# Inverse row sums widened by GpSimd and spread by two transposes, kv low halves on GpSimd, and new orders of issue

## The diff under test

Three things change. The reciprocals of a pair of heads are first repeated 64 times along the free dimension by a new GpSimd step (`inverse_wide`), and TensorE then spreads them with two 128-row transposes in place of four 64-column matmuls. `kv_lo` moves from VectorE to GpSimd. The orders of issue of all engines and the bank table are written anew; the projection weights' high and low halves are made in iteration 0 ahead of the batch's own work, and `hidden_scaled` runs in one iteration instead of two.

```diff
 def spread_inverse(b, k, pair):                      # TensorE
-    if at(b, 0) and pair == 0:
-        pe.wait_ge(sig.wmean_ready, 2)
-    pe.wait_ge(sig.rinv_ready, PAIRS * b + pair + 1)
-    if due(PAIRS * b + pair):
-        pe.wait_ge(sig.o_scaled, PAIRS * b + pair)
+    pe.wait_ge(sig.inverse_cols, PAIRS * b + pair + 1)
     for qt in range(TT):
-        for h in range(2):
-            mm = nc.tensor.matmul(pv_ps[DH * h:DH * h + DH, S + qt * P:S + (qt + 1) * P],
-                                  rinv[:, pair % 2, qt, h:h + 1].broadcast_to([P, DH]), identf[:, :], start=True, stop=True)
+        mm = nc.tensor.transpose(pv_ps[:, S + qt * P:S + (qt + 1) * P], inverse[:, qt * P:(qt + 1) * P], identf[:, :])
     mm.then_inc(sig.inverse_psum, 1)
...
 def sums_inverse(b, k, pair):                        # VectorE
     dve.wait_ge(sig.exp_done, 2 * (UNITS * b + 2 * pair + 2))
+    if due(PAIRS * b + pair - 1):
+        dve.wait_ge(sig.inverse_cols, PAIRS * b + pair - 1)
...
-def kv_lo(b, k, j):                                  # VectorE
-    dve.wait_ge(sig.kvT_hi, 4 * b + j + 1)
-    nc.vector.tensor_tensor(kvT_l[...], zT[...], kvT_h[...], ALU.subtract).then_inc(sig.kvT_lo, 1)
...
+def kv_lo(b, k, j):                                  # GpSimd
+    pool.wait_ge(sig.kvT_hi, 4 * b + j + 1)
+    nc.gpsimd.tensor_tensor(kvT_l[...], zT[...], kvT_h[...], ALU.subtract).then_inc(sig.kvT_lo, 1)
+
+def inverse_wide(b, k, pair):                        # GpSimd
+    pool.wait_ge(sig.rinv_ready, PAIRS * b + pair + 1)
+    if due(PAIRS * b + pair):
+        pool.wait_ge(sig.o_scaled, PAIRS * b + pair)
+    nc.gpsimd.tensor_scalar(inverse (as p g o, o=64), rinv[:, pair % 2, :, :] broadcast_to([P, 2 * TT, DH]),
+                            1.0, 0.0, ALU.mult, ALU.add).then_inc(sig.inverse_cols, 1)
...
 GpSimd's iteration:
-    n, a, c, d, e = (batch(t, par, lag) for lag in (-1, 0, 2, 3, 4))
-    hidden_scaled(e, 2); x_deviation(a); hidden_scaled(e, 3); x1_deviation(c); ctx_deviation(n)
-    hidden_scaled(d, 0); hidden_scaled(d, 1)
+    n, a, b, c, d = (batch(t, par, lag) for lag in (-1, 0, 1, 2, 3))
+    ctx_deviation(n); kv_lo(a, 0); inverse_wide(b, 0); kv_lo(a, 1); kv_lo(a, 2); kv_lo(a, 3)
+    inverse_wide(b, 1); x1_deviation(c); hidden_scaled(d, 0); inverse_wide(b, 2); x_deviation(n)
+    hidden_scaled(d, 1); hidden_scaled(d, 2); hidden_scaled(d, 3); inverse_wide(b, 3)
...
 ScalarE, weights(t == 0) and kv_hi(batch 0, j == 3):
-    act.wait_ge(sig.affine_ready, 1)                 # at t == 0
-    projections_hi()                                 # after kv_hi(0, 3)
+    projections_hi()                                 # at t == 0
+    feed_forward_loads()                             # after kv_hi(0, 3): w1, w2 loads and tanh, once part of projections_hi
...
 VectorE: projections_lo() moves from kv_lo(0, 3) to weights(t == 0)
 USES: the 29 bank uses in another order, with other banks; ctxT with lag -1 instead of 0
 TensorE, ScalarE, VectorE, SyncE: the same steps in another order in iteration()
```

More of the change, by code:

```diff
@@ L207, in build @@
             rinv_ready = sem("rinv_ready")
+            inverse_cols = sem("inverse_cols")
             inverse_psum = sem("inverse_psum")
@@ L291, in last_use @@
                 t, n = (t, n) if n >= 0 else (t - 1, n + len(USES))
-                if isinstance(t, int) and t < 0:
+                if isinstance(t, int) and t < FIRST:
                     return None
@@ L349, in load_residual @@
             def load_residual(b, k):
+                if at(b, 0):
+                    sp.wait_ge(sig.wT_psum, 32)
                 if due(TT * b):
@@ L387, in iteration @@
             def iteration(t, par):
-                n, b, c, e = (batch(t, par, lag) for lag in (-1, 1, 2, 4))
+                n, a, b, c, d, e = (batch(t, par, lag) for lag in (-1, 0, 1, 2, 3, 4))
+                if c:
+                    transpose_probs(*c, 3)
+                if a:
+                    load_x(*a)
+                if d:
+                    transpose_quantised(*d)
+                if c:
+                    transpose_probs(*c, 4)
+                    transpose_probs(*c, 5)
+                    load_residual(*c)
+                if n:
+                    load_ctx(*n)
                 if c:
                     transpose_probs(*c, 6)
-                    load_residual(*c)
                     transpose_probs(*c, 7)
-                if n:
-                    load_ctx(*n)
                 if b:
@@ L520, in ctxT @@
             def ctxT(b, k, part):
+                if at(b, 0) and part == 0:
+                    pe.wait_ge(sig.const_ready, 1)
                 pe.wait_ge(sig.ctx_normed, TT * (b + 1))
@@ L601, in iteration @@
             def iteration(t, par):
-                a, b, c, d, e = (batch(t, par, lag) for lag in (0, 1, 2, 3, 4))
-                if a:
-                    ctxT(*a, 0)
+                n, a, b, c, d, e = (batch(t, par, lag) for lag in (-1, 0, 1, 2, 3, 4))
+                if d:
+                    f1(*d, 3)
+                if c:
+                    pv(*c, 2)
                 if b:
                     sim(*b, 0)
-                if c:
-                    pv(*c, 2)
+                    q(*b, 1)
+                    sim(*b, 1)
                 if d:
-                    f1(*d, 3)
                     f1(*d, 4)
-                if a:
-                    ctxT(*a, 1)
+                if b:
+                    v(*b, 1)
                 if d:
@@ L616, in iteration @@
                 if b:
-                    sim(*b, 1)
                     v(*b, 2)
@@ L622, in iteration @@
                     v(*b, 3)
-                if e:
-                    f2(*e, 0)
+                if d:
+                    f1(*d, 6)
                 if c:
                     pv(*c, 3)
+                if d:
+                    f1(*d, 7)
                 if b:
@@ L630, in iteration @@
                     xT(*a, 0)
+                if e:
+                    f2(*e, 0)
                 if b:
                     sim(*b, 3)
-                if d:
-                    f1(*d, 6)
+                if e:
+                    f2(*e, 1)
                 if b:
                     spread_inverse(*b, 0)
[L637 to L640, removed]
                 if c:
                     wo(*c, 0)
+                    wo(*c, 1)
                 if a:
                     xT(*a, 1)
-                if c:
-                    wo(*c, 1)
+                if n:
+                    ctxT(*n, 0)
                 if b:
@@ L651, in iteration @@
                     v(*a, 0)
+                if b:
+                    sim(*b, 5)
+                if a:
                     k(*a, 0)
@@ L656, in iteration @@
                     k(*a, 1)
+                    k(*a, 2)
                     q(*a, 0)
[L658 to L664, removed]
                 if d:
@@ L672, in iteration @@
                 if c:
[L673 to L676, removed]
+                    first_units(*c)
                 if b:
                     sim(*b, 7)
+                if c:
+                    f1(*c, 0)
+                    f1(*c, 1)
                 if a:
                     k(*a, 3)
-                    q(*a, 1)
+                if c:
+                    f1(*c, 2)
                 if b:
                     spread_inverse(*b, 2)
+                if n:
+                    ctxT(*n, 1)
             iterations(pe, iteration, weights)
@@ L741, in kv_affine @@
             def kv_affine(b, k, j):
+                if at(b, 0) and j == 0:
+                    act.wait_ge(sig.affine_ready, 1)
                 act.wait_ge(sig.kvT_psum, 4 * b + j + 1)
@@ L848, in iteration @@
                 n, a, b, c, d = (batch(t, par, lag) for lag in (-1, 0, 1, 2, 3))
[L849 to L860, removed]
+                if b:
+                    q_copy(*b, 1)
+                    exp(*b, 0)
+                    probs_hi(*b, 0)
                 if c:
@@ L863, in iteration @@
                 if b:
[L864 to L870, removed]
+                    v_hi_(*b, 1)
+                if d:
+                    middle_tap(*d, 3)
                 if b:
@@ L873, in iteration @@
                     probs_hi(*b, 1)
+                    v_hi_(*b, 2)
+                if c:
+                    inverse_copy(*c, 3)
+                if d:
+                    middle_tap(*d, 4)
+                if b:
                     v_hi_(*b, 3)
                 if a:
-                    kv_hi(*a, 1)
+                    kv_hi(*a, 0)
                 if d:
-                    middle_tap(*d, 4)
                     middle_tap(*d, 5)
-                if a:
-                    kv_affine(*a, 2)
+                if n:
+                    ctx_norm(*n)
                 if c:
                     out_hi(*c, 3)
+                if a:
+                    kv_hi(*a, 1)
+                    kv_affine(*a, 2)
                 if b:
-                    inverse_copy(*b, 0)
                     exp(*b, 2)
+                if d:
```

(172 more changed lines are left out.)

79 lines of the change are left out of this document (22 added, 57 removed).

## What the kernel has to compute

```python
def xattn(ctx, latents):                 # both 256 x 512, per batch
    xn = layernorm(ctx, gm, bm); ln = layernorm(latents, gl, bl)
    q = ln @ Wq
    k, v = split(concat([xn, ln], -2) @ Wkv)          # 512 keys
    attn = softmax(q @ k.T * 8 - rowmax)              # per head, 256 x 512
    return (attn @ v) @ Wout

def ffn(x):
    h = bit_linear(x, w1)                # act_quant per token, ternary weights
    h = silu(depthwise_conv1d(h, width 3) + b)
    return bit_linear(h, w2)

x = x + tanh(g_xattn[0]) * xattn(ctx_1024, _layernorm(x))
x = x + tanh(g_ffn[0]) * ffn(_layernorm(x))
```

## The kernel as it stood

| | before |
| --- | --- |
| time, median of 3 | 2337.2 us (2333.24 to 2337.62) |
| time of the profiled execution | 2334.82 us |
| its span | 2333.0 us |
| TensorE busy over the span | 2157.5 us (92%) |
| VectorE busy | 2124.3 us (91%) |
| ScalarE busy | 1772.6 us (76%) |
| GpSimd busy | 488.9 us (21%) |
| chain that ended last | TensorE 67%, VectorE 16%, issue 5% |

### Profiler output for the unedited kernel

How to read it: one execution, slowest core, us unless ns; L and a number is a source line. 1 busy time by engine, 2 the same in 40 slices (tenths; PEclk the granted TensorE clock), 3 DMA queues, 4 the chain that set the end, 5 groups by cost and what they waited for, 6 DMA issues and landing times.

```text
span 2333.0 us, 44280 instructions
## 1 busy us (share of the span) xinstructions
PE 2157.5 (92%) x14408; PEld 1196.6 (51%) x14408; DVE 2124.3 (91%) x3437; ACT 1772.6 (76%) x3306; POOL 488.9 (21%) x528
## 2 busy tenths in 40 slices
PE   3889999999999999999999999999999999999754
PEld 1445555555555555555555555555555555555431
DVE  3477999999999999999999999999999999999976
ACT  4647888887878888787888888788887888888631
POOL 1500222112122211212222112122211212221121
PEclk9899999999999999999999999999999999999976
DMA  6234344444444344435444443444344434443410
GB/s 237 70 72 104 88 95 96 106 103 97 91 107 104 80 113 99 103 81 115 96 91 102 105 106 93 94 106 102 85 108 97 109 79 114 96 105 69 95 41 18
DMA packets 612595, 225.76 MB, mean 97 GB/s; under 512 B 575456, under 2 KB 575456, under 8 KB 611808
## 3 DMA queue, kind: packets, MB, share of 16 engines
q1 hardware_dynamic: 609712, 214.00, 39.9%
q10 hardware_dynamic: 2608, 8.39, 1.0%
HBM read 62.96 MB, written 16.78 MB: 34 GB/s over the span
## 4 chain that ended last, share of the span: by engine, by line
PE 67%; DVE 16%; issue 5%; ACT 1%; DVEq 0%; DMA 0%; POOL 0%; ACTq 0%; SPq 0%; POOLq 0%
PE gen L422 11%; PE gen L424 10%; PE gen L423 10%; PE gen L598 10%; PE sim_ps L482 9%; PE gen L590 6%; PE pv_ps L507 6%; DVE late L1088 3%; DVE late L1103 2%; PE pv_ps L493 2%; DVE probs L1023 2%; PE gen L517 2%; DVE late L1107 1%; DVE nmax L1018 1%; DVE late L1097 1%
## 5 line engine op out<-in xcount | busy, mean ns | idle before, releaser
L1317 POOL TENSOR_TENSOR late<-late,sc 128x1024 f32<-128x1024 f32 x126 | 312.1, 2499 | 512.2 <-ACT sc L811 512.2
L721 ACT ACTIVATE sim_ps<-sim_ps,nmax 128x512 f32<-128x512 f32 x512 | 338.0, 661 | 78.8 <-DVE nmax L1018 78.4
L1018 DVE TENSOR_REDUCE nmax<-sim_ps 128x2 f32<-128x1024 f32 x256 | 311.2, 1216 | 34.0 <-PE sim_ps L482 32.7
L1023 DVE SCALAR_TENSOR_TENSOR probs<-sim_ps,probs 128x1024 f16<-128x1024 f32 x256 | 311.0, 1215 | 15.0 <-ACT probs L728 10.7
L800 ACT ACTIVATE late<-late,cb,cw 128x256 f32<-128x256 f32 x512 | 275.4, 596 | 45.1 <-DVE late L1097 25.7
L482 PE MATMUL sim_ps<-k,q 64*128 64x512 f32 x1024 | 294.9, 653 | 15.2 <-DVE probs L1023 15.2
L590 PE MATMUL gen<-xqT,wT 128*128 128x256 bf16 x2048 | 261.9, 277 | 36.1 <-DVE late L1097 26.1
L728 ACT ACTIVATE probs<-sim_ps 128x1024 f16<-128x1024 f32 x256 | 262.3, 1025 | 7.6 <-DMA pT<-probs 0.6
L1289 POOL TENSOR_SCALAR nve<-nmv 128x2 f32<-128x2 f32 x32 | 6.2, 193 | 1185.8 <-DVE nmv L1001 1185.8
L598 PE MATMUL gen<-wT,late 128*128 128x512 bf16 x1024 | 237.4, 386 | 14.0 <-DVE late L1088 7.9
L590 PEld LDWEIGHTS gen<-xqT,wT 128*128 128x128 bf16 x2048 | 195.6, 99 | 103.6 <-issue 47.9
(11 more groups left out here) (126 smaller groups left out, 4055.4 us busy)
## 6 DMA issues: line engine op xcount, KB each, us to landing
cin<-in_ctx SPq DMA_DIRECT2D x32, 512.0 KB, 4.1
xin<-in_x SPq DMA_DIRECT2D x32, 512.0 KB, 5.2
late<-in_x SPq DMA_DIRECT2D x32, 512.0 KB, 4.6
out<-late SPq DMA_DIRECT2D x64, 256.0 KB, 2.6
late<-in_L_ffn_w ACTq DMA_DIRECT2D x1, 4096.0 KB, 17.8
pT<-probs SPq DMA_TRANSPOSE x256, 3.8
wT<-in_L_xattn_Wkv SPq DMA_DIRECT2D x1, 2048.0 KB, 12.1
late<-in_L_ffn_w ACTq DMA_DIRECT2D x1, 2048.0 KB, 8.5
```

What stands on the lines that cost most here:

```text
L721: nc.scalar.activation(sim_ps[:, s % 2, h, :], sim_ps[:, s % 2, h, :], ACT.Exp, bias=nmax[:, s % 2, h:h + 1], accum_out=psums[:, s // 2 % ...
L1018: nc.vector.tensor_reduce(nmax[:, s % 2, :], sim_ps[:, s % 2, :, :], AX.X, ALU.max, negate=True).then_inc(sig.max_ready, 1)
L1023: nc.vector.scalar_tensor_tensor(low, sim_ps[:, s % 2, :, :].rearrange("p h n -> p (h n)"), P_SC, high, ALU.mult, ALU.subtract) \
L1317: nc.gpsimd.tensor_tensor(part, part, sc2[:, :].rearrange("p (o n) -> p o n", o=1).broadcast_to([P, 4, S]), ALU.mult) \
```

## Timing with the edit

The edit cost 2.1% of the run time.

The change makes the kernel slower: 2384.48 us (median of 4 runs, 2383.82 to 2384.99) against 2335.93 us before, a ratio of 1.0209 with a 95% interval of 1.0191 to 1.0226.

What follows compares the result with a forecast made beforehand. The prediction took TensorE, barely ahead of a nearly full VectorE, to bound the steady stretch. From 2337 us it took 38 for spreads and 5 for the ramp, giving 2294, then added 4 for waits: 2298 us, range 2272 to 2325.

Steps and rivals of the forecast that it cites:

- TensorE: 0.30 us less for each of 128 spreads: Spreads on TensorE: two transposes take 0.29 us against 0.59 for four matmuls, saving 38 us on the path setting the end.
- VectorE: 2.7 us of each batch go with the low halves: Low halves leaving VectorE save it 2.7 us a batch against TensorE's 1.2; little of TensorE's 1.4 us gaps counted as closing.
- GpSimd: some 7.5 us more a batch: Low halves of about 1.25 us and widenings of about 0.6 add 7.5 us to GpSimd's 14.5 a batch, far from full.
- 4 us in all for new waits: Allowance for new waits over the whole kernel: 4 us added to 2294 us.
- Ramp: 5 us gained: Start of the run, TensorE busy only half of the first 100 us: projection weights come earlier, saving 5 us.
- drain: nothing: End of the run: no gain or loss counted.
- The strongest way to the other side: GpSimd's in-order queue: four widenings a batch each 0.6 us late cost 77 us, giving 2375; slower by over 0.2% had 0.11.

## Review

### Why the prediction was wrong

The forecast was 2298 us (2272 to 2325), with faster at 0.85; the kernel took 2384.48 us against 2335.93.

**The main cause.** The new orders put three of GpSimd's hidden-scaling steps, about 2.45 us each and back to back, over VectorE steps that read two tensors in SBUF. In every batch one or two of the convolution's first taps were held (at the place shown two of them took 3.36 us instead of 0.87), and in 14 of the 32 batches a low part of the output was too (2.50 us instead of 0.41). The low probabilities come behind these taps, and TensorE waited for them 57.0 us in 32 times, up to 3.3 us, against 15.2 us in 9 times before. In the middle of the run, from 400 to 2000 us, TensorE idled 79.8 us where it had idled 33.3, and this wait is 37.9 of them and was absent before; the granted clock of that stretch was 0.97, against 0.99. With the hidden-scaling steps cut to 8 of 256 columns the kernel took 2285.46 us, and with the same short steps stretched to their old length by work on two elements a partition 2308.64 us; TensorE's wait for the low probabilities was then 1.7 us in all. So the data traffic of these steps costs the changed kernel 76 us, more than the 49 us by which it is slower than the one before, and it is no matter of GpSimd being busy. The Trainium skill, in "SBUF — State Buffer", section "Who interferes with whom", says that a VectorE instruction with two SBUF inputs contends with GpSimd instructions that read SBUF, and that the loser blocks altogether; the rows agree: the two held steps end 0.3 us after a GpSimd step (1048.99 and 1048.70 us, 1054.00 and 1053.72), and the ones with a PSUM operand between them keep their 1.21 and 0.67 us.

**TensorE: 0.30 us less for each of 128 spreads, 38 us in all, on the path that sets the end.** The saving of a spread was even larger than forecast: two transposes hold TensorE 0.22 us, where the four matmuls held it 0.59. The step that failed is the last: that all of it comes off the end. With the widening alone put into the kernel before, TensorE's busy time fell by 51.9 us and the time by 13 only. Most of the rest went into its waits: 19.1 us for the widening itself, 14.6 us more for VectorE's dequantised products, 4.8 us more for the low probabilities. VectorE became the fuller engine, 261.1 us busy of 266. Before, the two stood at 260.5 and 256.4 us of 266, so by these rows a gain on TensorE alone is worth at most some 1 us a batch before VectorE is the fuller one.

**VectorE: 2.7 us of each batch go with the low halves, over twice TensorE's 1.2, and VectorE keeps ahead more easily.** This failed most. The prediction took it that what leaves VectorE's queue makes it that much less busy. The 91.5 us of low halves did leave, but VectorE's busy time fell by 9.6 us, since its first taps and low output parts grew by 117. The prediction counted what moved and not what GpSimd's work does to VectorE's, though the row of the quantising step in the profile before (985 ns on the mean, 694 after) showed such collisions already. The moved low halves do it too: with the hidden scaling cut short, 30 of the first taps were still held until one of them ended.

**GpSimd: some 7.5 us more a batch, far from full, and 4 us in all for new waits.** The prices were near: a low half took 1.16 us and a widening 0.40 (1.25 and 0.6 forecast), and GpSimd was busy 28% of the span. The 4 us were not: the 28 batches from the first to the 29th took 46.8 us more.

**Ramp: 5 us gained; drain: nothing.** The ramp went the other way by 22.9 us. The load of the first x fell behind 4 MB of weights, and the low halves and widenings, now on GpSimd, fell behind 29 us of weight rounding that nothing had waited for in the kernel before. With the rounding moved behind the low halves and the load of the first x put back ahead of the weights, the changed kernel took 2361.06 us, 23.4 less. The drain gave back 18.5 us that the prediction did not count: the last three batches took 150.3 us instead of 168.8. This came with the new orders: in the kernel before with the widening alone it stayed at 170.4. No run here shows which of them does it.

**The strongest way to the other side** was that each of the four widenings of a batch comes 0.6 us late behind GpSimd's other steps, for 2375 us. It named the right engine and came near the time by another path, which is luck. In the changed kernel TensorE waited for the widening 19.7 us in the ramp and 0.8 us later on, and the harm went through VectorE. With the widening alone in the kernel before, such waits did come, 30 of them, and took 19.1 us in all.

**What stays open.** The kernel before had collisions too, and its hidden scaling was never cut down on the chip. In the middle of the run it had little to lose by them: of its 33.3 us of TensorE idle, 22.5 fall on the end of the loop and 10.6 on the wait for dequantised products. No run here shows an order that keeps the transposes and loses the collisions: with the low probabilities and maxima moved ahead of the taps, the kernel took 2404.70 us, because the quantising step behind them then held up ScalarE and, through a PSUM bank, TensorE. What the new bank table and the move of the low halves cost by themselves was not tried.

### What to carry to other kernels

Work moved to GpSimd is not free for VectorE because GpSimd is idle: lay its long steps that move much data over VectorE steps that read PSUM, and count each VectorE step with two SBUF inputs beneath them as held until the GpSimd step ends. A single SBUF input is no safe rule: in the kernel before, a quantising step that reads and writes SBUF took 2.34 us instead of 0.68 under a hidden-scaling step. An in-order engine that was off the critical path may carry long one-time work (here the rounding of weights); look there first when something urgent is put in its queue. And where two engines are both near full, price a saving on one by the other's slack, and read the start and the end of the run as stretches of their own.

### What the runs showed of the hardware

The kernel's loop runs over two batches in each pass, and its end costs time; how much depends on the order. In the run with the hidden scaling cut short and stretched to its old length, TensorE's first step of one pass is late by 3.68 us, and VectorE's first taps by 2.20:

```profile
1088.12 0.88 DVE L1103 SCALAR_TENSOR_TENSOR late<-late,cw 128x256 f32<-128x256 f32 x2 [2.20 <-issue]
...
1088.77 1.04 PE L589 MATMUL gen<-xqT,wT 128*128 128x256 bf16 x8 [3.68 <-issue]
1089.75 2.75 PE L504 MATMUL pv_ps<-pT,v 128*64 128x256 f16 x24
```

In the kernel before this wait was 2.0 us on the mean (22.5 us in 11 times), in the changed one 3.0 (33.3 in 11). With the hidden scaling cut short, with or without the stretching, a batch takes 63.5 us inside a pass and 70.2 or 68.7 across its end, more than the wait alone. The clock has a part in this: between 1090 and 1095 us the granted clock was 0.68, and the product with v above took 2.75 us, where the same 24 matmuls took 1.50 at 1048.52 us in the changed kernel. That the instructions of the next pass have to be fetched is what the Trainium skill offers ("Runtime: NRT & Kernel Launch", section "Instruction fetch mechanics": a taken branch out of the window stalls the fetch); the runs show the wait and not its cause.
